# Interleaving the queries' columns so that one DMA carries the row maxima

## The diff under test

The columns of the queries are stored with the row first, then the half c of the rows, then the head: `[s, c, h]` instead of `[h, c s]`. The four maxima of one partition then stand side by side in `q_hm`'s row, and one DMA writes them there straight from `mx`. The turn on TensorE and the copy on ScalarE go. The query copies and subtractions write with a stride of four elements. The row scores and the value products read their stationary operand with that stride.

```diff
-        q_hl = sb("q_hl", [P, B, 2, S], F32R)
-        q_hm = sb("q_hm", [DC + 1, B, 2, S], F32R)
-        mx = sb("mx", [P, B, 4])
-        mxt = sb("mxt", [4, B, P], F32R)
+        q_hl = sb("q_hl", [P, B, P, SC, 2], F32R)
+        q_hm = sb("q_hm", [DC + 1, B, P, SC, 2], F32R)
+        mx = sb("mx", [P, B, SC, 2], F32R)
-        p_hi = sb("p_hi", [P, B, SC, 2, S], F16)
-        p_lo = sb("p_lo", [P, B, SC, 2, S], F16)
+        p_hi = sb("p_hi", [P, B, SC, P, SC, 2], F16)
+        p_lo = sb("p_lo", [P, B, SC, P, SC, 2], F16)
...
             def put_maxima(e_pair, b):
-                wait(sp, mxt_set, 4 * e_pair + b + 1)
-                sp.dma_start(q_hm[DC:DC + 1, b].bitcast(F32).rearrange("o h (c s) -> o (h c) s", c=SC),
-                             mxt[:, b, :].bitcast(F32)).then_inc(mrow_in[b], 16)
+                wait(sp, max_set, 2 * (4 * e_pair + b) + 2)
+                sp.dma_start(q_hm[DC:DC + 1, b].bitcast(F32).rearrange("o s c h -> o s (c h)"),
+                             mx[:, b].bitcast(F32).rearrange("s c h -> s (c h)")).then_inc(mrow_in[b], 16)
...
                 for h in range(2):
-                    ins = nc.scalar.activation(q_hl[0:DC, b, h, :],
-                                               ps_a[DC * h:DC * h + DC, 0:S], ACT.Copy)
+                    ins = nc.scalar.activation(q_hl[0:DC, b, :, :, h].rearrange("k s c -> k c s"),
+                                               ps_a[DC * h:DC * h + DC, 0:S].rearrange("k (c s) -> k c s", c=SC),
+                                               ACT.Copy)
...
-            def maxima_row(p, b):
-                wait(act, mt_done, 4 * p + b + 1)
-                nc.scalar.activation(mxt[:, b, :], ps_s[0:4, 0, 0:P], ACT.Copy).then_inc(mxt_set, 1)
...
                 for h in range(2):
-                    ins = nc.vector.tensor_tensor(q_hl[DC:P, b, h, :], ps_a[DC * h:DC * h + DC, 0:S],
-                                                  q_hl[0:DC, b, h, :].bitcast(F32), ALU.subtract)
+                    ins = nc.vector.tensor_tensor(q_hl[DC:P, b, :, :, h].rearrange("k s c -> k c s"),
+                                                  ps_a[DC * h:DC * h + DC, 0:S].rearrange("k (c s) -> k c s", c=SC),
+                                                  q_hl[0:DC, b, :, :, h].bitcast(F32).rearrange("k s c -> k c s"),
+                                                  ALU.subtract)
...
                 wait(v, s_done, 2 * (4 * p + b) + nth + 1)
-                nc.vector.tensor_reduce(mx[:, b, 2 * h:2 * h + 2], ps_s[:, h, :].rearrange("p (c l) -> p c l", c=SC),
+                wait(v, mrow_in[b], 16 * p)
+                nc.vector.tensor_reduce(mx[:, b, :, h], ps_s[:, h, :].rearrange("p (c l) -> p c l", c=SC),
                                         AX_X, ALU.max).then_inc(max_set, 1)
...
-                if h == 0:
-                    wait(pe, mxt_set, e)
-                else:
-                    wait(pe, max_set, 2 * e)
+                wait(pe, max_set, 2 * e)
                 for c in range(SC):
-                    ins = mm(ps_s[:, h, S * c:S * c + S], q_hl[:, b, h, P * c:P * c + P],
+                    ins = mm(ps_s[:, h, S * c:S * c + S], q_hl[:, b, :, c, h],
                              k_hi[:, b * S:(b + 1) * S], True, True)
...
-            def turn_maxima(p, b):
-
-                wait(pe, max_set, 2 * (4 * p + b) + 2)
-                nc.tensor.transpose(ps_s[0:4, 0, 0:P], mx[:, b, :], ident).then_inc(mt_done, 1)
...
-                            ph = p_hi[:, b, j, h, P * c:P * c + P]
-                            pl = p_lo[:, b, j, h, P * c:P * c + P]
+                            ph = p_hi[:, b, j, :, c, h]
+                            pl = p_lo[:, b, j, :, c, h]
```

More of the change, by code:

```diff
@@ L162, in flamingo_kernel @@
             "xt_done", "f1_done", "f2_done", "f3_done", "nf_done", "k_done", "v_done"))
-        q_done, s_done, st_done, mt_done, pv_done = (sem(n) for n in (
-            "q_done", "s_done", "st_done", "mt_done", "pv_done"))
+        q_done, s_done, st_done, pv_done = (sem(n) for n in (
+            "q_done", "s_done", "st_done", "pv_done"))
         ctt_done, o_done, xt2_done, ffn_done = (sem(n) for n in (
@@ L169, in flamingo_kernel @@
             "xthi_set", "khi_set", "g_set", "mtsb_set", "mhi_set", "nhi_set"))
-        qhi_set, phi_set, mxt_set = (sem(n) for n in ("qhi_set", "phi_set", "mxt_set"))
+        qhi_set, phi_set = (sem(n) for n in ("qhi_set", "phi_set"))
         std_set, std2_set, xna_set = sem("std_set"), sem("std2_set"), sem("xna_set")
@@ L215, in flamingo_kernel @@
         LN_GROUPS = (range(0, 2), range(2, 4), range(4, NT))
-        def rows_first(p, b):
-            return b != 1 and is_at_most(p, NP - 3 if b == 3 else NP - 2)
         block = ctx.enter_context(nc.Block())
@@ L322, in step @@
                     wait(gp, pv_done, g - 3)
-                    nc.gpsimd.tensor_tensor(p_lo[:, b].rearrange("p j h s -> p (j h s)"), p_f32[:, b % 2, :],
-                                            p_hi[:, b].rearrange("p j h s -> p (j h s)"),
+                    nc.gpsimd.tensor_tensor(p_lo[:, b].rearrange("p j s c h -> p (j s c h)"), p_f32[:, b % 2, :],
+                                            p_hi[:, b].rearrange("p j s c h -> p (j s c h)"),
                                             ALU.subtract).then_inc(plo_set, 1)
@@ L411, in exps @@
                     fold_mt(p + 2)
-                if isinstance(p, int) and p == NP - 1 and b + 2 < B:
-                    maxima_row(p, b + 2)
                 wait(act, pv_done, g - 3)
-                nc.scalar.activation(p_hi[:, b].rearrange("p j h s -> p (j h s)"), scores_t,
+                nc.scalar.activation(p_hi[:, b].rearrange("p j s c h -> p (j s c h)"), scores_t,
                                      ACT.Exp).then_inc(phi_set, 1)
@@ L437, in _ @@
             fold_mt(1)
-            maxima_row(0, 0)
             normalise(6)
@@ L448, in step @@
                 for b in range(B):
-                    looks_1 = is_at_most(p, NP - 2) or b + 1 < B
-                    if looks_1 and not (isinstance(p, int) and p == NP - 1 and b >= 1):
-                        maxima_row(p + (b + 1) // B, (b + 1) % B)
                     opening = is_opening(p, b)
@@ L788, in scores_t @@
                     o = ps_t[:, b % 2, j, :]
-                    mm(o, k_hi[:, keys], q_hl[:, b].rearrange("k h s -> k (h s)"), True, False)
-                    ins = mm(o, k_lo[:, keys], q_hm[:, b].rearrange("k h s -> k (h s)"), False, True)
+                    mm(o, k_hi[:, keys], q_hl[:, b].rearrange("k s c h -> k (s c h)"), True, False)
+                    ins = mm(o, k_lo[:, keys], q_hm[:, b].rearrange("k s c h -> k (s c h)"), False, True)
                 ins.then_inc(st_done, 1)
-            def turn_maxima(p, b):
-                wait(pe, max_set, 2 * (4 * p + b) + 2)
-                nc.tensor.transpose(ps_s[0:4, 0, 0:P], mx[:, b, :], ident).then_inc(mt_done, 1)
             def values(p, b):
@@ L872, in _ @@
             fold_2(1)
-            turn_maxima(0, 0)
             sum_values(range(NT // 2, NT)).then_inc(v_done, 1)
@@ L885, in step @@
                 for b in range(B):
-                    looks_1 = is_at_most(p, NP - 2) or b + 1 < B
                     looks_2 = is_at_most(p, NP - 2) or b + 2 < B
-                    p1, b1 = p + (b + 1) // B, (b + 1) % B
                     p2, b2 = p + (b + 2) // B, (b + 2) % B
-                    if looks_1 and rows_first(p, b):
-                        turn_maxima(p1, b1)
                     opening = is_opening(p, b)
@@ L899, in step @@
                         fold_3(p + 1)
-                    if looks_1 and not rows_first(p, b):
-                        turn_maxima(p1, b1)
                     if looks_2 and not folds_3:
@@ L939, in step @@
                     if isinstance(p, int) and p == NP - 1 and b == B - 2:
-                        pe.wait_ge(mxt_set, STEPS)
+                        pe.wait_ge(max_set, 2 * STEPS)
                         turn_context(0, 0, 4)
```

## What the kernel has to compute

```python
q_hk = (layernorm(x) @ Wq.T).reshape(b, s, H, K)
q_big = einsum('bshk,hkq->bshq', q_hk, w_kc_q)
kv_rope = kv_c * cos + rotate_half(kv_c) * sin
q_r = einsum('bshq,hqr->bhsr', q_big, W_qr)
k_r = einsum('bld,hdr->bhlr', kv_rope, W_kr)
scores = einsum('bhsr,bhlr->bhsl', q_r, k_r)
attn = softmax(scores, axis=-1)
ctx_c = einsum('bhsl,bld->bhsd', attn, kv_rope)
ctx_lat = einsum('bhsd,hkd->bshk', ctx_c, w_kc_kv)
x = x + tanh(g_xattn) * (ctx_lat.reshape(b, s, H * K) @ Wo.T)
x = x + tanh(g_ffn) * (layernorm(x) @ (weight * scale[:, None]).T + bias)
```

## Where the time went without the edit

| | |
|---|---|
| time, median of three | 187.66 us |
| span of the profiled execution | 188.0 us |
| TensorE busy | 172.4 us (92%) |
| VectorE busy | 137.6 us (73%) |
| ScalarE busy | 125.9 us (67%) |
| GpSimd busy | 78.9 us (42%) |
| chain that ended last | PE 65%, DVE 14%, ACT 7%, DMA 6%, issue 5% |
| granted TensorE clock | full speed in nearly every slice |
| DMA `q_hm<-q_hl`, issue to landing | 2.3 us, median of 32 |

### Its profile

How to read it: one execution, slowest core, us unless ns; L and a number is a source line. 1 busy time by engine, 2 the same in 40 slices (tenths; PEclk the granted TensorE clock), 3 DMA queues, 4 the chain that set the end, 5 groups by cost and what they waited for, 6 DMA issues and landing times.

```text
span 188.0 us, 5027 instructions
## 1 busy us (share of the span) xinstructions
PE 172.4 (92%) x1768; PEld 148.6 (79%) x1768; DVE 137.6 (73%) x313; ACT 125.9 (67%) x241; POOL 78.9 (42%) x50
## 2 busy tenths in 40 slices
PE   0898987799999999999999999999989999999993
PEld 0667855687888797798788879779877999999992
DVE  4767978977875875977787587698874487777764
ACT  3358887587788787787778877878979823333410
POOL 0062004456554466445655446644758611111120
PEclk9999999999999999999999999999999999999998
DMA  5994323251343243144233422114110000001003
GB/s 172 319 289 147 88 57 80 62 145 50 99 114 107 50 140 85 42 126 127 62 99 104 113 54 72 31 34 123 32 29 4 0 3 29 29 28 33 0 5 112
DMA packets 10127, 15.47 MB, mean 82 GB/s; under 512 B 1536, under 2 KB 4864, under 8 KB 10112
## 3 DMA queue, kind: packets, MB, share of 16 engines
q1 hardware_dynamic: 10112, 15.28, 29.2%
HBM read 9.96 MB, written 1.05 MB: 59 GB/s over the span
## 4 chain that ended last, share of the span: by engine, by line
PE 65%; DVE 14%; ACT 7%; DMA 6%; issue 5%; DVEq 0%; SPq 0%; ACTq 0%
PE ps_a L719 16%; PE ps_s L719 15%; PE ps_t L719 14%; PE ps_c L719 14%; DVE mx L558 6%; DMA f1w<-w_f_dram 6%; DVE q_hl L551 4%; PE ps_s L796 2%; ACT m_hi L347 1%; PE ps_t L822 1%; ACT q_hl L358 1%; PE ps_s L822 1%; DVE ga L623 1%; ACT p_hi L415 1%; PE ps_t L963 1%
## 5 line engine op out<-in xcount | busy, mean ns | idle before, releaser
L323 POOL TENSOR_TENSOR p_lo<-p_f,p_hi 128x1024 f16<-128x1024 f32 x32 | 68.4, 2139 | 56.8 <-ACT p_hi L415 50.0
L558 DVE TENSOR_REDUCE mx<-ps_s 128x2 f32<-128x512 f32 x64 | 43.5, 690 | 6.6 <-PE ps_s L719 5.1
L400 ACT ACTIVATE p_f<-ps_t 128x1024 f32<-128x1024 f32 x32 | 32.7, 1023 | 8.4 <-PE ps_t L719 8.3
L415 ACT ACTIVATE p_hi<-ps_t 128x1024 f16<-128x1024 f32 x32 | 32.6, 1020 | 0.0
L551 DVE TENSOR_TENSOR q_hl<-ps_a,q_hl 64x256 fp32r<-64x256 f32 x64 | 27.1, 423 | 3.5 <-ACT q_hl L358 2.0
L358 ACT ACTIVATE q_hl<-ps_a 64x256 fp32r<-64x256 f32 x64 | 24.2, 378 | 7.7 <-PE ps_a L719 7.3
L719 PEld LDWEIGHTS ps_c<-v_hi,p_hi 128*128 128x128 f16 x256 | 23.6, 98 | 6.3 <-issue 5.5
L719 PE MATMUL ps_s<-k_hi,q_hl 128*128 128x256 f32 x128 | 27.1, 295 | 1.1 <-ACT mxt L364 0.2
L719 PE MATMUL ps_c<-v_hi,p_hi 128*128 128x65 f16 x256 | 27.0, 196 | 0.2 <-DVE cx L568 0.2
L719 PE MATMUL ps_c<-v_lo,p_hi 128*128 128x64 f16 x256 | 26.7, 193 | 0.0
L719 PE MATMUL ps_c<-v_hi,p_lo 128*128 128x65 f16 x256 | 26.7, 193 | 0.0
(11 more groups left out here) (111 smaller groups left out, 357.6 us busy)
## 6 DMA issues: line engine op xcount, KB each, us to landing
q_hm<-q_hl SPq DMA_DIRECT2D x32, 128.0 KB, 2.3
wo<-w_o_dram SPq DMA_DIRECT2D x8, 320.0 KB, 2.9
f1w<-w_f_dram SPq DMA_DIRECT2D x8, 288.0 KB, 2.8
wq<-w_q_dram SPq DMA_DIRECT2D x8, 256.0 KB, 2.6
out_dram<-y SPq DMA_DIRECT2D x8, 128.0 KB, 1.8
kvr<-kv_rope_dram SPq DMA_DIRECT2D x1, 640.0 KB, 6.5
x_sb<-x_rows_dram SPq DMA_DIRECT2D x2, 256.0 KB, 3.6
wkr<-w_kr_dram SPq DMA_DIRECT2D x8, 64.0 KB, 1.9
```

The costliest lines, as they stand in the source:

```text
L323: nc.gpsimd.tensor_tensor(p_lo[:, b].rearrange("p j h s -> p (j h s)"), p_f32[:, b % 2, :], p_hi[:, b].rearrange("p j h s -> p (j h s)"), ...
L400: nc.scalar.activation(p_f32[:, b % 2, :], scores_t, ACT.Exp)
L415: nc.scalar.activation(p_hi[:, b].rearrange("p j h s -> p (j h s)"), scores_t, ACT.Exp).then_inc(phi_set, 1)
L558: nc.vector.tensor_reduce(mx[:, b, 2 * h:2 * h + 2], ps_s[:, h, :].rearrange("p (c l) -> p c l", c=SC), AX_X, ALU.max).then_inc(max_set, 1)
```

## A guess before measuring

The prediction took TensorE to bound the pair loop. From 187.7 us it took off 4.6 us for turns and added 1.5 us for strided accesses, about 184.6 us, range 181.5 to 193.5 us.

## Measured

Slower: a run takes 10.3% more time than it did.

The changed kernel took 207.5 us, the mean of 207.23 and 207.75 us, against 187.7 us: 19.8 us slower. The ratio on record is 1.103 (95% interval 1.097 to 1.110); the two times by themselves give 1.105. The profiled execution has a span of 205.7 us. The span of 188.0 us shown for the kernel before belongs to an execution some 2 us longer than usual, because other executions of it at 187.5 to 188.0 us have spans of 185.6 to 186.2 us. So the two traces differ by 17.7 us, not by 19.8.

A forecast was written before the change was run, and what follows sets the result against it.

The forecast's parts named there:

- the price of the strided accesses: Query copies and subtractions writing, and score and value matmul weights read, in strides of four elements: about 1.5 us lost in all.
- the four strided fp32 loads of a step: Weights of the four score matmuls in a step, read in strides of four elements; counted within the 1.5 us loss.
- 0.7 us of slack in a step: VectorE in each step of the pair loop: about 0.7 us of slack, given beside the small loss from strided accesses.
- The gain of the turns: TensorE chain, 32 steps: 31 x 0.11 = 3.4 us plus 8 x 0.15 = 1.2 us of waiting, at most 4.6 us.
- The named way to the slower side: 24 value matmuls a step: strided weights add 12 ns each, 9.2 us, giving about 192.5 us; slower overall 0.42.
- the DMA of 128 pieces of 16 bytes: Maxima's DMA, issued nearly a step before use: landing somewhat slower than the neighbouring copy's 2.3 us stays hidden.
- TensorE bounds the steady loop: Pair loop: TensorE busy for 92% of the span, about 3.9 us of its work a step, broken only by waits for VectorE.

## Looking back

### Why the prediction was wrong

**What was predicted and what came.** A gain to 184.6 us with a range up to 193.5 us was forecast, at most 4.6 us for the missing turns less 1.5 us for strided accesses. The kernel took 207.5 us instead of 187.7. The main cause is the stride of 16 bytes in the fp32 accesses to the queries.

**The step that failed most: the price of the strided accesses.** It was put at 1.5 us in all, with no row behind it. With the queries' writes and the row-score weights packed again, that is side by side, and all else as changed, the kernel took 189.0 us: these accesses cost 18.5 us. With only the writes strided it took 203.0 us (14.0 more), with only these weights 197.0 us (8.0 more), so the two overlap in part. In the steady loop they are nearly equal, 1.2 and 1.0 us for a pair of heads; in the opening the writes cost more. Each copy went from 378 to 629 ns, each subtraction from 423 to 639 ns, each load of 128 columns from 189 to 316 ns. The 16 bytes between elements do it: with only the heads interleaved, and so 8 bytes between the fp32 elements, they took 398, 424 and 197 ns, and the kernel 187.8 us. The Trainium skill ("SBUF — State Buffer", section "Door 1: The DMA port swizzle") speaks of SBUF lines of 16 bytes that need at least two hits each for full bandwidth. The fp32 numbers agree with that, with one element to a line slow and two to a line nearly as before. The fp16 weights do not quite: two of them to a line, 8 bytes apart, their loads took 117 ns and packed 98. What is left with the fp32 accesses packed, 1.3 us over the kernel before, comes from the fp16 weights and from the last pair of heads, where a VectorE operation of 0.74 us took 2.71 us and the clock fell; together they outweigh the gain of the missing turns.

**The weights cost TensorE its own time.** The prediction named the four strided fp32 loads of a step and gave them no price of their own. The two row-score matmuls behind the wait for the maxima held the chain for 0.74 us in the changed kernel, for 0.32 us in the kernel before and for 0.51 us with all weights and writes packed and the turn gone. With these weights packed and the writes strided, each of the three shorter steps of a pair was 0.16 to 0.18 us shorter than in the changed kernel.

**Slack was read from an average.** VectorE was said to have 0.7 us of slack in a step, and the writes were expected to fit into it. In three steps of four they nearly do: with the writes packed and the weights strided these steps were 0.01 to 0.12 us shorter, with the weights packed too up to 0.25 us. In the first step of each pair they do not. There copies, a matrix split, subtractions and reductions follow one another, and packing the writes took 0.82 us off it, out of 0.93 us that two copies and two subtractions had grown. The line of work, from the end of the query product to the row scores, was 4.2 us long before and 4.9 us in the changed kernel. TensorE works on other products during most of it, but the time in which it ran dry went from 0.18 to 0.82 us. With the writes packed it had no such gap. That step went from 4.01 to 4.99 us, the largest share of the 1.80 us that a pair grew. Of the writes' share in the loop about half is each engine's: with ScalarE's copies packed alone a pair took 16.97 us, with both engines packed 16.52, with neither 17.51.

**The gain of the turns was put at nearly twice its size.** Expected was at most 4.6 us. With nothing strided and only the turns and copies gone the kernel took 185.8 us, a gain of 1.3% (0.9% to 1.8%), about 2.5 us. A pair of heads gained 0.32 us, from 15.71 to 15.39, where four turns of 0.11 and 0.15 us of waiting had promised 0.59. Without the turn the query product behind it held the chain for 0.79 us instead of 0.71, so that of the 0.11 us only 0.03 were saved. And the wait for the maxima stayed, since the row scores wait for the same reductions.

**The named way to the slower side was the wrong one.** It was that the strided fp16 weights of the 24 value matmuls of a step would cost 12 ns each, 9.2 us in all, and give 192.5 us (its own terms add up to 192.3). Their loads did grow, from 98 to 117 ns, but the 24 matmuls held the chain for 0.91 us instead of 0.84, which is 3 ns each. Packing them took 0.17 us off a pair, which is 1.4 us over eight pairs. Their stride is 8 bytes; the fp32 accesses at 16 bytes were the costly ones.

**What held.** That the DMA of 128 pieces of 16 bytes stays hidden was right: it landed 2.0 us (median) after its issue in the changed kernel, and no wait of TensorE in the steady loop ends with it. That TensorE bounds the steady loop held too, in three steps of four: between 60 and 124 us it waited only in the first step of each pair, at most 0.5 us at a time.

### What to carry to other kernels

Before a layout is changed to save one small operation, list every operation that reads or writes it and the byte distance between its neighbouring elements. Here 16 bytes added 0.8 to 1 ns per fp32 element or column on three engines, and 8 bytes less than 0.1 ns. Look for the step in which the engines wait for one another in a row: there longer operations on engines with slack in the average added 0.82 of the 0.93 us by which they had grown. And the piece of a small operation on the chain is not its price, since the next operation may take over part of it, as the turn's 0.11 us shrank to 0.03.

### What the runs showed of the hardware that was not expected

A VectorE operation with all operands in SBUF can stand still for a whole GpSimd operation. `wffn_lo` (128x512, in the last pair) took 0.74 us in the kernel before, with the stride of two elements and with nothing strided. It took 2.60 to 2.71 us in the other five kernels: the changed one, the one with only the writes packed, with only the row-score weights, with both, and with ScalarE's copies alone. The timeline of VectorE and GpSimd of the changed kernel:

```profile
157.62 2.15 POOL L313 TENSOR_TENSOR p_lo<-p_f,p_hi 128x1024 f16<-128x1024 f32 x1 [1.82 <-ACT p_hi L400]
157.70 2.60 DVE L645 SCALAR_TENSOR_TENSOR wffn_lo<-wffn,tanhs,wffn_hi 128x512 fp32r<-128x512 f32 x1
```

And of the kernel with nothing strided:

```profile
137.69 0.74 DVE L645 SCALAR_TENSOR_TENSOR wffn_lo<-wffn,tanhs,wffn_hi 128x512 fp32r<-128x512 f32 x1
137.75 4.78 POOL L316 TENSOR_TENSOR p_lo<-p_f,p_hi 128x1024 f16<-128x1024 f32 x2 [1.10 <-ACT p_hi L402]
```

Where GpSimd began 0.08 us earlier, VectorE ended 0.53 us after GpSimd did; where VectorE began 0.06 us earlier, GpSimd's two operations took 4.78 us instead of the 4.23 of an undisturbed two. So a shift of a tenth of a microsecond goes with 1.9 us more for this operation, and from step 31 to step 32 the changed kernel took 4.46 us instead of 3.00. With both fp32 accesses packed the two records start within 0.01 us of each other, and VectorE was held, so which came first cannot be read there. A tiny product of 128x1 (`ga`) took 2.17 us in the kernel before, where it ended within 0.01 us of a GpSimd operation, and 0.35 us with nothing strided. The Trainium skill ("SBUF — State Buffer", section "Who interferes with whom") says that VectorE operations with two SBUF inputs contend with GpSimd's reads and that the order of issue decides who is blocked; these rows agree.

The granted clock also fell to 1.2 GHz for some microseconds in several of the slower traces, in the opening or near the end: 34 to 38 us in the changed kernel, 142 to 144 us with both fp32 accesses packed. With only the row-score weights packed it was lower for a time too (0.72 from 15 to 20 us). In the kernel with nothing strided no slice short of the last shows it. How much of the 19.8 us it holds was not isolated; an estimate is about 1 us, because the one step of the opening in which most of the fall lies took 5.18 us in the changed kernel, and at full clock 4.18 us with only the writes packed and 3.85 us with only the row-score weights packed. The steady loop, where the clock was full in both traces, gives 9.1 us without it.
